# Two gathers under way instead of three for the first part's blocks

## The chip, the cores and the metric

The kernel runs on one core of a Trainium2 chip. The metric is the device time of one execution in microseconds (us). The profile and the trace come from one profiled execution of the kernel before.

## The reference, cut to what matters

The input x is 4 sequences of 2048 tokens, 256 features each, all in float32. Four residual layers follow one another, each on a layer norm of x:

```
x = x + delta_rule_attention(norm(x))          # short convolutions, a recurrence over the tokens, 16 heads
x = x + mixture_of_experts(norm(x))            # 32 experts, 8 of them chosen for each token, and a shared one
x = x + state_space_scan(norm(x))              # a recurrence over the tokens, 16 states
x = x + quantized_linear(norm(x))              # blocks of 32 quantized to a grid of 6 bits, 256x256 matmul
```

In the second layer each token's result is the weighted sum of its 8 experts' rows:

```
gathered = take_along_axis(outs_t, topk_idx[:, :, None], axis=1)
final = (gathered * topk_w[:, :, None]).sum(1)
```

## The kernel before

The tokens are cut into 16 blocks (NB) of 512 rows (128 tokens of each of the 4 sequences). A block has 4 columns (NC) of 128 rows, one row a partition. The work has three phases that overlap.

The first phase runs the attention and the routing of all blocks. For each token it writes 8 copies (TOPK) of the normalized row to DRAM, one to each chosen expert's region of `scr_xs`. POOL issues these scatters at line 904, 128 rows of 1 KB each, with one under way at a time.

The second phase runs the experts over tiles of 256 rows: SP loads a tile's rows (`xt`, 256 KB) and its expert's weights (`wr`, 384 KB), TensorE turns and multiplies, ScalarE and VectorE do the gate (VectorE's product `h` is line 1799), and the ScalarE queue stores the result (`scr_ys<-y`, 256 KB). The blocks are split into a first part, blocks 0 to 10 (FIRST = 11), and a second part, blocks 11 to 15. The tiles of the first part are all done before the third phase starts on the first part's blocks. The 111 tiles of the second part are done in between the third phase's work on the first part's blocks: in the loops of TensorE, ScalarE and VectorE a counter called `share` deals out nine tile steps to each block. When the loop has passed block 9 (FIRST - 2), the rest of the tiles follow at once.

The third phase goes block by block. For each column POOL gathers the 8 expert rows of 128 tokens: 8 indirect DMAs at line 923, each of 128 rows of 1 KB (128 KB), from `scr_ys` into `yg`, a ring of 6 columns (NG). VectorE adds the 8 rows to the residual, weighted (`combine`, line 1851). Then come the scan of the third layer and the quantized matmul of the fourth. In VectorE's program order the columns 0 and 1 of block i+2 are combined at the end of the turn of block i, the columns 2 and 3 of block i+1 early in its turn, and the tile steps stand between them, so that a combine that waits holds back the tile steps behind it.

On POOL the gathers of all columns are issued in order. Three kinds of wait stand before them. At blocks 0 and 11 POOL waits until the part's tiles are all stored (`s_ys`). From column 6 on it waits until the ring has room (`s_comb`). And before each gather it waits until an earlier gather has landed (`s_yg`, four semaphores in turn): for the blocks of the first part the gather three places earlier, for those of the second part the one two places earlier. So up to three gathers, or up to two, are under way at a time. There are 11 x 32 = 352 gathers in the first part and 5 x 32 = 160 in the second.

Of the kernel before, what the change touches and what calls it, by code (L numbers as in the profile page):

```python
# [92 lines left out]
def network_kernel(nc, x, wproj, wo, wdelta, wb_state, wgate, wc_state, wshared, wexp, wquant, sel,  # L93
# [4 lines left out]
    FIRST = NB * 11 // 16  # L98
# [9 lines left out]
    with ExitStack() as ctx:  # L108
# [786 lines left out]
        @block.gpsimd  # L895
        def _(pool):
            for i in range(NB):
                pool.wait_ge(s_idx, i + 1)
                for c in range(NC):
                    for k in range(TOPK):  # L900
                        sent = (NC * i + c) * TOPK + k
                        if sent:
                            pool.wait_ge(s_scat, 16 * sent)
                        nc.gpsimd.indirect_dma_start(  # L904
                            xs[int(i >= FIRST)][:, :], bass.IndirectOffsetOnAxis(idx[:, i % NR, c, k:k + 1], 0),
                            xn_r[:, i % NR, c, :], None).then_inc(s_scat, 16)

            pool.wait_ge(s_idx_y, NB)
            fetched = 0
            for i in range(NB):  # L910
                h = int(i >= FIRST)
                if i in (0, FIRST):
                    for n in range(NY):
                        pool.wait_ge(s_ys[n], 16 * (-(-(sum(NTH[:h + 1]) - n) // NY)))
                for c in range(NC):
                    n = NC * i + c
                    if n >= NG:
                        pool.wait_ge(s_comb, n - NG + 1)
                    for k in range(TOPK):
                        landed = fetched - (3 if i < FIRST else 2)  # L920
                        if landed >= 0:
                            pool.wait_ge(s_yg[landed % 4], 16 * (landed // 4 + 1))
                        nc.gpsimd.indirect_dma_start(  # L923
                            yg[:, n % NG, k, :], None,
                            ys[h][:, :], bass.IndirectOffsetOnAxis(idx_y[:, i, c, k:k + 1], 0))\
                            .then_inc(s_yg[fetched % 4], 16)
                        fetched += 1
# [1080 lines left out]
```

## Time and profile before

| | us |
|---|---|
| median of 3 runs | 3275.16 |
| lowest and highest of the 3 | 3269.39, 3280.84 |
| profiled execution, its own time | 3278.32 |
| span of the trace in it | 3276.5 |
| first gather of the first part issued, from the span's start | 2298.1 |
| first gather of the second part issued | 2929.1 |

The third phase fills the last 978 us of the span. Times in the rows count from the start of the span. In the rows PE is TensorE, PEld its weight loads, DVE VectorE, ACT ScalarE, POOL GpSimd and SP SyncE. A gather counts as busy on POOL only while it is issued; its landing is the time from the start of its issue until its data is in place, of which the trace has a part of the gathers.

### The profile page before, as it was taken

What the parts mean: (1) busy time and instruction counts of PE and PEld (TensorE: products, weight loads), DVE (VectorE), ACT (ScalarE), POOL (GpSimd) and SP (SyncE); (2) the same over time, 40 slices, a digit from 0 to 9 for tenths busy, and PEclk for the clock granted to TensorE, in tenths of its full rate; (3) what the DMA queues carried; (4) which work ended last, traced back from release to release, by engine and by line L of the source; (5) the groups of instructions that cost most, each with busy time, mean ns of one, the idle gap of its engine ahead of it and who ended that gap; (6) DMA issues with size and microseconds to landing.
All of it is one profiled execution on the core that took longest, in us unless ns stands there. A gap on an engine that the chain in (4) does not pass through costs nothing.

```text
span 3276.5 us, 109894 instructions
## 1 busy us (share of the span) xinstructions
PE 2606.7 (80%) x46188; PEld 1965.5 (60%) x46188; DVE 2133.2 (65%) x4701; ACT 1577.3 (48%) x2635; POOL 1056.3 (32%) x1028
## 2 busy tenths in 40 slices
PE   4568888788888887887799999999888888874354
PEld 2345555565555565655578888888766666652232
DVE  3878998889998988886332222222257676785665
ACT  5445545555556554541334444444464646552232
POOL 0000333323333333233222111110456665545660
PEclk8778988888888888886799999999899999997676
DMA  7000111111111111321479999999877777743331
GB/s 260 8 10 25 48 63 63 60 61 63 61 55 56 53 64 63 140 71 54 133 255 338 341 344 338 343 332 322 297 253 240 245 243 244 238 147 97 98 97 28
DMA packets 240352, 511.81 MB, mean 156 GB/s; under 512 B 38771, under 2 KB 63861, under 8 KB 239733
## 3 DMA queue, kind: packets, MB, share of 16 engines
q1 hardware_dynamic: 133396, 270.32, 24.9%
q0 software_dynamic: 49152, 134.28, 12.9%
q10 hardware_dynamic: 57312, 100.16, 8.4%
q8 instruction: 368, 6.03, 0.8%
q14 instruction: 124, 1.01, 0.1%
HBM read 303.82 MB, written 200.80 MB: 154 GB/s over the span
## 4 chain that ended last, share of the span: by engine, by line
DMA 59%; PE 17%; issue 9%; DVE 6%; SPq 5%; POOL 3%; ACT 2%; POOLq 0%; DVEq 0%; ACTq 0%
DMA scr_xs<-xn_r,idx 37%; DMA yg<-scr_ys,idx_y 20%; PE ps L638 7%; PE ps L646 3%; POOL yg L923 3%; PE ps L627 2%; SPq L875 1%; SPq L868 1%; DVE tmp L1499 1%; DMA xt<-scr_xs 1%; DVE tu L1502 1%; PE ps L390 1%; DVE conv L1423 1%; SPq L878 1%; SPq L871 1%
## 5 line engine op out<-in xcount | busy, mean ns | idle before, releaser
L904 POOL DMA_INDIRECT scr_xs<-xn_r,idx x512 | 537.5, 1050 | 1714.7 <-DMA scr_xs<-xn_r,idx 1388.7
L923 POOL DMA_INDIRECT yg<-scr_ys,idx_y x512 | 518.6, 1013 | 429.6 <-DMA yg<-scr_ys,idx_y 284.2
L638 PE MATMUL ps<-xT,wr 128*128 128x256 f32 x2544 | 612.7, 384 | 0.0
L1799 DVE TENSOR_TENSOR h<-sg,ps 128x256 f32<-128x256 f32 x318 | 132.7, 420 | 647.6 <-ACT sg L1157 646.8
L638 PEld LDWEIGHTS ps<-xT,wr 128*128 128x128 f32 x2544 | 467.2, 193 | 65.3 <-issue 12.9
L646 PE MATMUL ps<-wr,h 128*128 128x256 f32 x1272 | 330.9, 383 | 41.8 <-ACT y L968 28.0
L1851 DVE SCALAR_TENSOR_TENSOR x<-yg,wsel,x 128x256 f32<-128x256 f32 x512 | 247.5, 486 | 154.4 <-DMA yg<-scr_ys,idx_y 135.0
L1157 ACT ACTIVATE sg<-ps 128x256 f32<-128x256 f32 x318 | 122.3, 385 | 375.6 <-PE ps L638 374.5
L646 PEld LDWEIGHTS ps<-wr,h 128*128 128x128 f32 x1272 | 241.5, 191 | 81.2 <-issue 32.9
L968 ACT ACTIVATE y<-ps 128x512 f32<-128x512 f32 x318 | 189.9, 597 | 185.2 <-PE ps L646 185.2
L460 PE MATMUL ps<-sq,w_proj 128*128 128x512 f32 x512 | 250.9, 627 | 4.0 <-ACT raw L1009 1.5
L1502 DVE TENSOR_TENSOR tu<-tu,tmp 128x60 f32<-128x60 f32 (+14 forms) x480 | 243.0, 506 | 16.5
L968 ACT ACTIVATE xT<-ps 128x512 f32<-128x512 f32 x382 | 224.9, 595 | 56.0 <-PE ps L377 30.4
L1499 DVE TENSOR_TENSOR tmp<-tu 128x60 f32<-128x60 f32 (+14 forms) x480 | 241.2, 502 | 13.4
L390 PE MATMUL ps<-nq,kne 32*32 32x64 f32 x8192 | 184.2, 253 | 79.5 <-issue 42.3
L390 PEld LDWEIGHTS ps<-nq,kne 32*32 32x32 f32 x8192 | 164.7, 130 | 100.8 <-issue 68.5
L627 PE MATMUL ps<-identity,xt 128*128 128x128 f32 x1272 | 195.9, 277 | 23.7 <-DMA xt<-scr_xs 23.5
L1423 DVE SCALAR_TENSOR_TENSOR conv<-raw,conv_w,conv 128x512 f32<-128x512 f32 x288 | 194.8, 744 | 17.2 <-ACT raw L1009 17.2
L627 PEld LDWEIGHTS ps<-identity,xt 128*128 128x128 f32 x1272 | 159.5, 143 | 63.4 <-DMA xt<-scr_xs 23.4
L420 PEld LDWEIGHTS ps<-r_sb,tt 32*32 32x32 f32 x8192 | 128.2, 145 | 104.1 <-DVE r_sb L1516 62.6
L420 PE MATMUL ps<-r_sb,tt 32*32 32x16 f32 x8192 | 135.7, 206 | 61.0 <-DVE r_sb L1516 37.5
L500 PE MATMUL ps<-xT,w_shared 128*128 128x512 f32 x256 | 148.1, 709 | 38.4 <-DVE oT L1643 37.8
(232 smaller groups left out, 4064.3 us busy)
## 6 DMA issues: line engine op xcount, KB each, us to landing
wr<-in_wexp SPq DMA_DIRECT2D x318, 384.0 KB, 4.8
xt<-scr_xs SPq DMA_DIRECT2D x318, 256.0 KB, 4.5
scr_ys<-y ACTq DMA_DIRECT2D x318, 256.0 KB, 4.6
scr_xs<-zeros SPq DMA_DIRECT2D x128, 256.0 KB, 3.1
x_in<-in_x SPq DMA_DIRECT2D x64, 128.0 KB
x_res<-in_x SPq DMA_DIRECT2D x64, 128.0 KB
scr_xs<-xn_r,idx POOLq DMA_INDIRECT x512, 3.4
scr_x<-x_res SPq DMA_DIRECT2D x16, 512.0 KB
```

The source lines that it names most:

```text
L390: last = pe.matmul(ps[quad(q), AP + g, b * 128 + e * 64:b * 128 + e * 64 + 64], kne[quad(q), e, g, at], nq[quad(q), i % 2, :, g, at], star ...
L420: last = pe.matmul(ps[quad(q), RU, D + u * HD:D + (u + 1) * HD], tt[quad(q), c // 2, :, (c % 2) * H + u], r_sb[quad(q), u * HD:(u + 1) * H ...
L460: last = pe.matmul(ps[:, bank, :], w_proj[:, k, w, g * P:(g + 1) * P], xT[:, k, :], start=k == 0, stop=k == G - 1)
L627: last = pe.transpose(ps[:, bank, k * TILE + r * P:k * TILE + (r + 1) * P], xt[:, t % NX, r, k * P:(k + 1) * P], identity[:])
L638: last = pe.matmul(ps[:, bank, half * TILE:(half + 1) * TILE], wr[:, t % NW, at:at + EI], xT2[:, t % NH, k, :], start=k == 0, stop=k == G - 1)
L646: last = pe.matmul(ps[:, bank, r * D:(r + 1) * D], h2[:, t % NH, r * P:(r + 1) * P], wr[:, t % NW, 2 * G * EI:], start=True, stop=True)
L904: nc.gpsimd.indirect_dma_start(xs[int(i >= FIRST)][:, :], bass.IndirectOffsetOnAxis(idx[:, i % NR, c, k:k + 1], 0), xn_r[:, i % NR, c, :], ...
L923: nc.gpsimd.indirect_dma_start(yg[:, n % NG, k, :], None, ys[h][:, :], bass.IndirectOffsetOnAxis(idx_y[:, i, c, k:k + 1], 0))\
L968: nc.scalar.activation(dst, src, func, **more).then_inc(s_xe[bank], 1)
L1499: sT.did(V.tensor_tensor(part, tu[:, :, j + 1:, j:j + 1].broadcast_to([P, 2, rows, j]), tu[:, :, j:j + 1, 0:j].broadcast_to([P, 2, rows, j ...
L1502: sT.did(V.tensor_tensor(tu[:, :, j + 1:, 0:j], tu[:, :, j + 1:, 0:j], part, ALU.add))
L1851: last = V.scalar_tensor_tensor(row, yg[:, n % NG, k, :], wsel[:, i, c, k:k + 1], row, ALU.mult, ALU.add)
```

## The change

The number of gathers under way becomes two for all blocks. Before gather n, POOL waits for the landing of gather n - 2 in both parts; before the change it was n - 3 in the first part.

```
--- before.py
+++ after.py
@@ -917,7 +917,7 @@
                     if n >= NG:
                         pool.wait_ge(s_comb, n - NG + 1)
                     for k in range(TOPK):
-                        landed = fetched - (3 if i < FIRST else 2)
+                        landed = fetched - 2
                         if landed >= 0:
                             pool.wait_ge(s_yg[landed % 4], 16 * (landed // 4 + 1))
                         nc.gpsimd.indirect_dma_start(
```

## Rows read from the trace of the kernel before

**Rows 1.** The page's chain of work that ended last, by engine and line.

```profile
DMA 59%; PE 17%; issue 9%; DVE 6%; SPq 5%; POOL 3%; ACT 2%; POOLq 0%; DVEq 0%; ACTq 0%
DMA scr_xs<-xn_r,idx 37%; DMA yg<-scr_ys,idx_y 20%; PE ps L638 7%; PE ps L646 3%; POOL yg L923 3%; PE ps L627 2%; SPq L875 1%; SPq L868 1%; DVE tmp L1499 1%; DMA xt<-scr_xs 1%; DVE tu L1502 1%; PE ps L390 1%; DVE conv L1423 1%; SPq L878 1%; SPq L871 1%
```

**Rows 2.** Line 923, the first part's gathers: their issues, idle time before them, landing.

```profile
L923 POOL DMA_INDIRECT yg<-scr_ys,idx_y x352: 940/947/1991, 2298.1 to 2902.1; - x176
...
  DMA yg<-scr_ys,idx_y: 192.9, 173
  issue: 57.7, 176
...
  DVE x L1851: 2.3, 2
...
  DVE x L1851: 49.4, 6
...
DMA to landing us min/median/max: 2.7/4.2/7.8
```

**Rows 3.** Line 923, the second part's gathers, the same view.

```profile
L923 POOL DMA_INDIRECT yg<-scr_ys,idx_y x160: 941/947/1966, 2929.1 to 3199.9; - x160
...
DMA to landing us min/median/max: 2.7/2.8/3.8
```

**Rows 4.** Timeline of VectorE: combines of columns 8, 40, 42 with 43, and 44.

```profile
2455.60 2.04 DVE L1851 SCALAR_TENSOR_TENSOR x<-yg,wsel,x 128x256 f32<-128x256 f32 x4
...
2905.04 2.04 DVE L1851 SCALAR_TENSOR_TENSOR x<-yg,wsel,x 128x256 f32<-128x256 f32 x4
...
2914.93 8.37 DVE L1851 SCALAR_TENSOR_TENSOR x<-yg,wsel,x 128x256 f32<-128x256 f32 x16
...
2946.60 4.23 DVE L1851 SCALAR_TENSOR_TENSOR x<-yg,wsel,x 128x256 f32<-128x256 f32 x8 [0.34 <-DMA yg<-scr_ys,idx_y]
```

**Rows 5.** All that VectorE waited for from 2420 to 2920 us: total, times, longest.

```profile
DVE h L1799 <- ACT sg L1157: 124.8, 43, 7.5
```

**Rows 6.** Timeline of POOL where the second part begins: start, duration, idle before.

```profile
2902.14 1.28 POOL L923 DMA_INDIRECT yg<-scr_ys,idx_y  x1 [0.30 <-issue]
2929.13 0.94 POOL L923 DMA_INDIRECT yg<-scr_ys,idx_y  x1 [25.71 <-DMA scr_ys<-y]
```

**Rows 7.** The chain in order of time, early gathers: start, us, what.

```profile
2299.35 7.18 DMA yg<-scr_ys,idx_y
2306.54 0.26 issue
2306.80 5.76 DMA yg<-scr_ys,idx_y
```

**Rows 8.** Busy time of the engines, granted clock, DMA share and GB/s by stretch.

```profile
2298.00:2348.00 50.00, 42.84 (x206) 36.42 (x205) 12.42 (x29) 19.32 (x39) 25.47 (x27) 0.93 0.91 309
2348.00:2904.00 556.00, 476.09 (x2764) 374.00 (x2765) 372.40 (x781) 320.07 (x558) 326.92 (x326) 0.95 0.75 243
2930.00:3200.00 270.00, 117.94 (x700) 74.06 (x700) 176.23 (x342) 77.91 (x127) 164.56 (x160) 0.73 0.34 97
```

**Rows 9.** Line 923 from 2290 to 2350 us, the first 28 gathers: landing.

```profile
DMA to landing us min/median/max: 3.9/5.6/6.2
```

**Rows 10.** Line 904, the scatters from 1750 to 2250 us: landing.

```profile
DMA to landing us min/median/max: 3.7/5.0/7.1
```

**Rows 11.** Line 904, the scatters from 400 to 1600 us: landing.

```profile
DMA to landing us min/median/max: 2.4/2.9/5.2
```

**Rows 12.** Stretches of those scatters, columns as in rows 8.

```profile
400.00:1600.00 1200.00, 974.01 (x30967) 686.96 (x30966) 1014.86 (x2370) 602.70 (x909) 377.82 (x354) 0.84 0.19 65
1750.00:2250.00 500.00, 492.50 (x2582) 428.64 (x2581) 127.22 (x233) 239.29 (x484) 92.00 (x94) 1.00 0.98 338
```

More of the change, by code:

```diff
@@ L919, in _ @@
                     for k in range(TOPK):
-                        landed = fetched - (3 if i < FIRST else 2)
+                        landed = fetched - 2
                         if landed >= 0:
```

## The prediction

> **What bounds the kernel now.** I read the chain of waits first [rows 1]. Two kinds of DMA make up 57% of it: the scatters of the first phase, which the change does not touch, and the gathers into `yg`, 20% of 3276.5 us, some 655 us. The third phase lasts 978 us (2298.1 to 3276.5), so in most of it a gather that lands is the next thing on the chain.
>
> Next comes the gathers' own line, one stretch for each depth. In the first part, with three under way, 352 gathers are issued between 2298.1 and 2902.1 us [rows 2]: 604.0 / 351 = 1.72 us a gather. In the second part, with two, 160 are issued between 2929.1 and 3199.9 [rows 3]: 270.8 / 159 = 1.70 us. The equal periods hide different landings: median 4.2 us in the first part against 2.8 in the second. The windows show what goes with that: DMA engines 0.75 to 0.91 busy in the first part, 0.34 in the second [rows 8].
>
> Then: who waits for whom. POOL idled 192.9 us for gathers to land and only 2.3 us for room in the ring [rows 2]. So the gathers run as fast as their depth allows, and VectorE does not hold them back. VectorE, for its part, waited for gathers 6 times, 49.4 us, in the first part [rows 2], but from 2420 to 2920 us its waits name only ScalarE's gate [rows 5]. So after the first columns the blocks go at the pace of the tile steps. Column 8 is combined at 2455.60 and column 40 at 2905.04 [rows 4]: 449.4 us for 8 blocks, 56.2 us a block, which is 1.756 us for each of its 32 gathers. The gathers at 1.72 are only just quicker. At the end of the part they are ahead: the last was issued at 2902.14, and POOL then idled 25.7 us for the last tiles to be stored [rows 6].
>
> **The change part by part.** No instruction is added or removed: the same 512 gathers and waits stand in the same order. What moves is one condition on 352 gathers: n now waits for n - 2. Behind a waiting gather only later gathers stand on POOL; behind those, VectorE's combine, and behind a combine in VectorE's order the tile steps, hence TensorE, ScalarE, and the loads and stores of the tiles.
>
> *The slack.* The second part began at 2929.1, that is 631.0 us after the first gather, or 1.793 us for each of 352. A period p above that delays the second part by 352 p - 631.0. The tiles do not add to it: in VectorE's order the last tile step comes before column 42's combine, so their stores end while columns 42 and 43 are still being gathered. VectorE will reach column 44 later against its gather than now, since the work between columns 43 and 44 lies between 2923.3 (2914.93 + 8.37) and 2946.60 [rows 4], most of it busy; but in the second part VectorE waits for most columns, so this lag is absorbed. The rest, 347.4 us from 2929.1 to the end, stays.
>
> *The period.* From a landing to the next issue takes 0.26 us [rows 7]. With two under way and even landings the period is (landing + 0.26) / 2. At the second part's 2.8 that is 1.53, where 1.70 is measured; the rest is unevenness. No row shows two under way beside the tiles' traffic, so I bound it.
> - Lower bound: the second part's 1.70 us [rows 3], the same gathers under lighter load. 352 x 1.70 = 598 us, less than 631: nothing is lost.
> - Upper bound: each place of the three is now used for 3 x 1.72 = 5.16 us. If that stays, p = 2.58: 352 x 2.58 - 631.0 = +277 us.
>
> Between them the question is how much of a landing is the gathers' own queue, which shrinks, and how much is other traffic. The scatters tell: always one under way, 128 rows of 1 KB too. At a DMA share of 0.19 they land in 2.9 us, at 0.98 in 5.0 [rows 10 to 12]. Gathers, three deep at a share of 0.91, land in 5.6 [rows 8, 9]. So the load alone takes a single transfer to 5.0, and two more companions cost about 0.6, one of them 0.3. In the whole first part the excess over light load is 4.2 - 2.8 = 1.4 against 5.6 - 2.8 = 2.8, half; so I take half of 0.3, and the landing with two becomes 4.05. Under load p = (4.05 + 0.26) / 2 = 2.16.
>
> The load also thins out. A block brings the same nine tiles, whose own pace takes 56.2 us; in that time 56.2 / 2.16 = 26.0 gathers go. The other 6.0 run while VectorE stands in a combine and the tiles stand with it, at the second part's 1.70: 10.2 us. A block then takes 66.4 us, p = 2.07.
>
> Sum: 352 x 2.07 = 728.6; less 631.0 is +97.6 us. On the profiled execution's own 3278.3 that is 3375.9; it stands 3.2 above the median of the runs shown (3275.16), so the forecast for a median is 3373 us, 3.0% slower.
>
> The Trainium skill has a price for such a transfer: "DMA: Bandwidth & Descriptors", section "Anatomy of one DMA — SWDGE (gpsimd) path", gives a DMA issued by GpSimd a fixed 2.0 us plus its bytes over 436 GB/s. An estimate from it is 2.3 us for 128 KB, whatever else runs, and two under way would then go at 1.28 us each, with nothing lost. The trace differs: 2.8 us at light load and 4.2 beside the tiles [rows 2, 3].
>
> **The rivals.**
> *Mild, 3302 to 3350 us.* If more of the landing is the gathers' own queue, it falls to 3.5, halfway to light load: p = 1.88 under load, 29.9 gathers in a block's 56.2 us, 2.1 more at 1.70, 59.8 us a block, 352 x 1.87 - 631.0 = +27, 3302 us. For it: bunched landings. Against: the scatters at 5.0 with nothing beside them in their queue.
>
> *Heavy, above 3429 us.* If the load does not thin out and the landing stays at 4.2, p = 2.23 throughout: +154, 3429; at the upper bound it is 3552. TensorE's clock could help it: it was granted 0.95 while TensorE was busy 476 of 556 us, and 0.73 at 118 of 270 [rows 8]. A thinner first part could get the lower grant. At 0.73 the 476 us become 619, with the 80 us of idle 699, still under the 729 of the gathers; a lower grant would begin to count.
>
> *No loss, or faster.* The landing falls with the depth because the gathers' row of the DMA engines is always backlogged and gets a fixed share of turns. Then leaving out the third changes no period: 1.72 stays under 1.756, and the time is 3275. This decides if p stays under 1.793. If the landing fell to the light 2.8, p could be 1.53 even beside the tiles, VectorE's 49.4 us of early waits would shrink with the first 64 gathers, 64 x (1.72 - 1.53) = 12 us, and the time would be 3263, faster. Against both: 5.0 us for a lone scatter under load [rows 10]. The Trainium skill speaks for the first: "DMA: Bandwidth & Descriptors", section "Queues, rings and completion order", says that an engine goes round the queue rows that have work, one packet a turn; a row that always has work would keep its pace at either depth. The trace bears it out little, since the lone scatter had nothing ahead of it in its own row and still took 5.0 us.
>
> **How the numbers follow.** The forecast (p from 2.0 to 2.23, 3350 to 3429 us) gets 0.55, the mild case 0.22, the heavy 0.14, no loss 0.06, faster 0.03. The likeliest is 3373. The range, 3298 to 3440, takes in the forecast and the mild case whole with a few us on either side; it leaves out no loss and faster (0.09) and what of the heavy case lies above 3440, some 0.11. A difference of 0.3% (10 us) is about what a measurement can tell from no change. Slower gets 0.91, same 0.06, faster 0.03.
>
> **What would show it.** Right: the first part's line has 352 gathers at 2.0 to 2.2 us each; landing falls only to about 4; POOL idles for landings far more than 193 us; VectorE's waits name `yg` again about once a block, some 10 us each; the 25.7 us before the second part are gone and it begins near 3027; from there to the end it is still about 347 us. DMA share in the first part falls to about 0.65. Wrong: a landing near 3 us with the period under 1.79 (no loss), or TensorE's clock lower and VectorE waiting for the gate rather than for `yg` (the heavy case by another way).

## The result, and the profile after

The changed kernel takes 3395.15 us (median of 8 runs, 3381.78 to 3399.40) against 3273.53 for the kernel before (median of 8). The ratio is 1.0365, with a 95% interval of 1.0344 to 1.0386: some 120 us slower. The forecast was 3373 us, with a range of 3298 to 3440.

Line 923 of the changed kernel, the first part's gathers and then the second part's (the fields as in [rows 2, 3]: issue duration, first and last start, idle before, landing):

```profile
L923 POOL DMA_INDIRECT yg<-scr_ys,idx_y x352: 940/947/1956, 2291.3 to 3045.0; - x176
...
  DMA yg<-scr_ys,idx_y: 373.0, 287
...
  issue: 25.4, 64
...
DMA to landing us min/median/max: 2.7/3.4/6.8
...
L923 POOL DMA_INDIRECT yg<-scr_ys,idx_y x160: 941/947/1979, 3047.7 to 3320.1; - x160
```

The first part's gathers now take (3045.0 - 2291.3) / 351 = 2.147 us each, where they took 1.72 [rows 2]. POOL idles 373.0 us for landings, up from 192.9, while the median landing has come down from 4.2 to 3.4 us. The second part's gathers, which the change does not touch, keep their pace: (3320.1 - 3047.7) / 159 = 1.71.

The timeline of POOL at the border of the two parts:

```profile
3045.04 0.95 POOL L923 DMA_INDIRECT yg<-scr_ys,idx_y  x1 [0.30 <-DMA yg<-scr_ys,idx_y]
3047.69 0.95 POOL L923 DMA_INDIRECT yg<-scr_ys,idx_y  x1 [1.70 <-DMA yg<-scr_ys,idx_y]
```

The 25.71 us for which POOL stood there waiting for the tiles' stores [rows 6] are gone; a gather's landing ends this wait too. From the first gather to the second part are now 3047.69 - 2291.3 = 756.4 us, where there were 631.0: +125.4. The first gather happened to start 6.8 us earlier, and from 3047.69 to the end of the span (3396.6) are 348.9 us, where there were 347.4. 125.4 - 6.8 + 1.5 = 120.1 us, which is the whole difference of the two spans. That sum is bookkeeping and comes out in any case; what it tells is that the loss lies ahead of the second part.

What VectorE waited for from 2444 to 3040 us (total, times, longest), and its timeline over one block of the changed kernel:

```profile
DVE x L1851 <- DMA yg<-scr_ys,idx_y: 115.2, 17, 13.3
DVE h L1799 <- ACT sg L1157: 100.2, 30, 7.6
```

```profile
2763.57 4.26 DVE L1851 SCALAR_TENSOR_TENSOR x<-yg,wsel,x 128x256 f32<-128x256 f32 x8 [3.08 <-DMA yg<-scr_ys,idx_y]
2767.75 0.41 DVE L1799 TENSOR_TENSOR h<-sg,ps 128x256 f32<-128x256 f32 x1
2781.43 4.24 DVE L1851 SCALAR_TENSOR_TENSOR x<-yg,wsel,x 128x256 f32<-128x256 f32 x8 [13.27 <-DMA yg<-scr_ys,idx_y]
```

Where VectorE named only ScalarE's gate [rows 5], gathers now come first. It stands twice in each block, at columns 2 and 3 (here 3.08 and 13.27 us), and in between it does a single tile step. The blocks' pace follows: column 8 is combined at 2476.42 and column 40 at 3023.91, 547.5 us for 8 blocks, 68.4 us a block against 56.2 [rows 4]. These 8 blocks make 98 of the 125.4 us; the rest arises before column 8, which is combined 185.1 us after the first gather (2476.42 - 2291.3) where it was 157.5 (2455.60 - 2298.1 [rows 4]).

The windows of the changed kernel (columns as in [rows 8]), first the first part from 2341 us on, then two blocks, each cut into the stretch in which columns 1 and 2 are gathered and the one in which columns 3 and 0 are:

```profile
2341.00:3047.00 706.00, 523.51 (x2898) 404.68 (x2896) 387.41 (x812) 330.49 (x575) 336.60 (x332) 0.87 0.62 198
...
2723.30:2763.30 40.00, 33.22 (x202) 27.15 (x204) 25.84 (x46) 24.44 (x43) 16.95 (x16) 0.96 0.75 243
2763.30:2793.60 30.30, 18.13 (x88) 12.46 (x89) 14.38 (x38) 7.79 (x13) 15.65 (x16) 0.73 0.43 127
2793.60:2832.60 39.00, 32.23 (x198) 26.31 (x196) 25.94 (x45) 24.44 (x43) 16.07 (x17) 0.98 0.76 248
2832.60:2860.90 28.30, 18.95 (x88) 12.57 (x88) 14.35 (x38) 7.79 (x13) 15.97 (x17) 0.74 0.45 138
```

The DMA share has fallen from 0.75 [rows 8] to 0.62, but not evenly. While the tiles move it is 0.75 to 0.76, and 16 gathers take 40.0 or 39.0 us; while VectorE stands, the tiles stand with it, the share is 0.43 to 0.45, and 16 gathers take 30.3 or 28.3 us. TensorE's granted clock, a mean over each stretch, goes up and down with it: 0.96 to 0.98 in the one half, with TensorE busy 33.2 of 40.0 us, and 0.73 to 0.74 in the other, with 18.1 of 30.3.

### The profile page after: what moved, and what is told of

Read it like the earlier page. It is cut to its first block, busy times and chain, and to the rows that moved or that the text cites. A ratio compares the mean times of both kernels' runs of the same rounds, so it can differ in the third digit from the quotient of the medians.

```text
span 3396.6 us, 109894 instructions
## 1 busy us (share of the span) xinstructions
PE 2641.8 (78%) x46188; PEld 1982.3 (58%) x46188; DVE 2133.9 (63%) x4701; ACT 1578.1 (46%) x2635; POOL 1060.6 (31%) x1028
## 4 chain that ended last, share of the span: by engine, by line
PE 29%; DMA 28%; DVE 22%; issue 11%; SPq 5%; ACT 3%; POOL 1%; POOLq 0%; DVEq 0%; ACTq 0%
DMA yg<-scr_ys,idx_y 27%; PE ps L638 7%; DVE tmp L1499 5%; DVE tu L1502 5%; PE ps L390 4%; DVE conv L1423 4%; PE ps L646 3%; PE ps L420 2%; PE ps L627 2%; PE ps L468 2%; PE ps L500 2%; PE ps L476 2%; SPq L868 1%; SPq L875 1%; PE ps L511 1%
## 5 line engine op out<-in xcount | busy, mean ns | idle before, releaser
L627 PEld LDWEIGHTS ps<-identity,xt 128*128 128x128 f32 x1272 | 159.9, 143 | 59.9 <-DMA xt<-scr_xs 19.5
L500 PE MATMUL ps<-xT,w_shared 128*128 128x512 f32 x256 | 146.4, 702 | 32.7 <-DVE oT L1643 32.2
```

The costliest lines, as they stand in the source:

```text
L627: last = pe.transpose(ps[:, bank, k * TILE + r * P:k * TILE + (r + 1) * P], xt[:, t % NX, r, k * P:(k + 1) * P], identity[:])
```

## The experiments

The theory: a gather lands late because of the tiles' traffic; the landing, shared by the gathers under way, is the period; and a longer period costs only what exceeds the tile steps' own pace and the slack at the end of the part. Its rivals: the landing is mostly the gathers' own queue; a lost place costs the same at every gather; the cost is one fixed price a transfer. Every kernel below is the kernel before with the edit shown. Times are compared with runs of the kernel before on the same chip.

**One under way in the first part (d1).** The strongest dose of the same change.

```
-                        landed = fetched - (3 if i < FIRST else 2)
+                        landed = fetched - (1 if i < FIRST else 2)
```

> One gather under way in the first part. Theory: the period is landing plus 0.26; the tiles' traffic thins out further, so the landing lies between 3.0 and 3.7 us, the period between 3.3 and 4.0: 352 x 3.6 - 631 = 640 us slower, 3910 (3800 to 4050). Rival (landing is mostly the gathers' own queue, in proportion to their number): landing near 2.0 to 2.2, period little above 2.15, 3400 to 3500.

Measured in one run: 3904.58 us, against 3279.05 before. The first part's line 923 and its window in d1:

```profile
L923 POOL DMA_INDIRECT yg<-scr_ys,idx_y x352: 944/944/1956, 2302.0 to 3553.0; - x176
...
DMA to landing us min/median/max: 2.6/2.8/6.9
```

```profile
2352.00:3554.00 1202.00, 532.97 (x2908) 413.86 (x2906) 393.15 (x823) 331.83 (x577) 337.37 (x340) 0.72 0.38 118
```

The period is (3553.0 - 2302.0) / 351 = 3.564 us. For three, two and one under way it is 1.72, 2.15 and 3.56. So the gathers do not keep their pace when fewer are under way, and the rival in which leaving one out changes no period is refuted; so is the one by which a lone gather would land in 2.0 to 2.2 us. With a single one the period less the 0.26 us of the next issue is about the mean landing: 3.30 us (the trace's 352 landings average 3.24), where the median is 2.8. The median tells too little of it: the late landings, up to 6.9 us, pull the mean up by nearly half a microsecond.

**The tiles' traffic cut, at depth two and three (lean2, lean3).** In both, the second part's tiles load a quarter of each row and of each expert's weights, with as many loads as before; the experts compute on what is left in the buffers. (Cut: each load takes its first `some` elements.)

```
+                some = 2 * D if h == 0 else D // 2
...
+                some = EW if h == 0 else EW // 4
...
-                        landed = fetched - (3 if i < FIRST else 2)
+                        landed = fetched - 2          # lean2; lean3 keeps the line
```

> The changed kernel (two under way throughout), in which the second part's tiles load a quarter of their rows and of their experts' weights, so that those experts compute on what is left in the buffers; the number of loads and of all other instructions is the same. Theory (the traffic of the tiles makes the landing long): the DMA share in the first part falls to about 0.5, the landing to about 3.2, the period to 1.75 to 1.85, so nearly the whole loss is gone: 3270 to 3310. Rival (fixed cost of one transfer, or the gathers' own queue): period stays at 2.15, 3380 to 3400.

> The kernel before (three, then two under way) with the same lean loads as lean2: the second part's tiles load a quarter of their rows and weights, and compute on what is left in the buffers. Theory: the blocks still go at the tile steps' 56 us; only the first columns' gathers get quicker: 3250 to 3275. The difference lean2 - lean3 is the cost of the depth at low traffic: under 40 us by the theory, about 120 us by the rival that a lost place costs the same at any load.

Measured: lean2 3291.70 us, ratio 1.0042 (1.0022 to 1.0062); lean3 3253.09, ratio 0.9921 (0.9891 to 0.9951). Line 925 of lean2 (two lines were added ahead of it) and its window in the first part, then who waited for line 925's gathers in lean3, its window, and its combines of columns 8 and 40:

```profile
L925 POOL DMA_INDIRECT yg<-scr_ys,idx_y x352: 940/946/2001, 2291.0 to 2934.1; - x176
...
DMA to landing us min/median/max: 2.7/3.0/5.7
```

```profile
2341.00:2934.00 593.00, 494.13 (x2839) 384.19 (x2838) 382.43 (x801) 323.66 (x564) 331.92 (x323) 0.93 0.50 154
```

```profile
  DVE x L1853: 8.0, 3
```

```profile
2336.00:2842.00 506.00, 439.89 (x2563) 344.34 (x2562) 344.21 (x721) 290.49 (x508) 311.45 (x316) 0.95 0.56 169
```

```profile
2423.80 2.04 DVE L1853 SCALAR_TENSOR_TENSOR x<-yg,wsel,x 128x256 f32<-128x256 f32 x4
...
2874.71 2.04 DVE L1853 SCALAR_TENSOR_TENSOR x<-yg,wsel,x 128x256 f32<-128x256 f32 x4
```

Same depth, same instructions, less traffic: the period goes from 2.147 to (2934.1 - 2291.0) / 351 = 1.832 us, and two under way cost 39 us (3291.7 - 3253.1) instead of 120. A rival would be that the lean loads make the tile steps themselves faster. They do not: a block of lean3 takes (2874.71 - 2423.80) / 8 = 56.4 us, as before the change. So most of the loss hangs on the bytes that the tiles move beside the gathers, and the rival by which the period stays at 2.15 us is refuted. The 39 us that are left, against a forecast of under 40, are made up of two parts: 352 x 1.832 is still 14 us over the 631.0, and lean3 is itself 26 us below the kernel before. VectorE's waits for gathers are down to 8.0 us in it, from 49.4 [rows 2], all of them in the first columns.

**Where the loss arises (early2, mid2, late2).** Two under way in blocks 0 and 1, in blocks 2 to 8, or in blocks 9 and 10 alone.

```
+                        landed = fetched - (3 if 2 <= i < FIRST else 2)                              # early2
+                        landed = fetched - (2 if 2 <= i < FIRST - 2 or i >= FIRST else 3)            # mid2
+                        landed = fetched - (3 if i < FIRST - 2 else 2)                               # late2
```

> Two gathers under way in blocks 0 and 1 alone, three in blocks 2 to 10. Theory (the landing under the tiles' traffic, divided by the depth, is the period, and only what exceeds the slack counts): the first 64 gathers go at about 2.3 us as in the changed kernel instead of 1.83, 30 us later; VectorE waits for each of these columns, holding the tile steps back, and later blocks go at the tiles' 56 us and give nothing back: 20 to 30 us slower than before. Rival (a lost place costs the same at every gather, 122 us over 352): 64 x 0.35 = 22 us slower. Second rival (the chain makes it up later, as the gathers with three are quicker than the tiles): under 10 us.

> Two under way in blocks 2 to 8 alone, three in blocks 0, 1, 9 and 10 (second part as before). Theory: each of these 7 blocks goes at the changed kernel's 68.4 us instead of 56.2, 85 us in all, less a few us of lead; VectorE holds the tile steps back, so the tiles' stores end late as well and the 25.7 us before the second part are not used up: 70 to 85 us slower than before. Together with two in blocks 0 and 1 (23) and two in blocks 9 and 10 (none) that makes 93 to 108, less than the 121 of the whole change, because alone the last blocks are covered by slack that the whole change has already spent. Rival (costs add up block by block): 121 - 23 - 0 = 98 us.

> Two under way in blocks 9 and 10 alone, three in blocks 0 to 8. Theory: the last 64 gathers go at about 2.0 to 2.1 us instead of 1.72, some 22 us later in all; that fits into the 25.7 us for which POOL waits for the last tiles' stores anyway, and into the lead of the gathers over VectorE: no change, within 8 us. Rival (each gather's delay counts, wherever it stands): 64 x 0.35 = 22 us slower.

Measured, by the ratios: early2 1.0078 (1.0056 to 1.0100), or +26 us of 3274.7; mid2 1.0253 (1.0226 to 1.0280), or +83 us of 3267.2; late2 1.0002 (0.9984 to 1.0019), no change. The border of the parts on POOL's timeline, in late2 and then in early2:

```profile
2937.13 0.95 POOL L923 DMA_INDIRECT yg<-scr_ys,idx_y  x1 [0.31 <-issue]
2939.97 0.95 POOL L923 DMA_INDIRECT yg<-scr_ys,idx_y  x1 [1.89 <-DMA yg<-scr_ys,idx_y]
```

```profile
2909.81 0.94 POOL L923 DMA_INDIRECT yg<-scr_ys,idx_y  x1 [0.30 <-issue]
2944.98 0.94 POOL L923 DMA_INDIRECT yg<-scr_ys,idx_y  x1 [34.23 <-DMA scr_ys<-y]
```

In late2 the late gathers have used up POOL's idle time at the border, and the time has not changed: a rival by which each gather's delay counts wherever it stands gave 22 us here, well outside the interval. In early2 that idle time is still there (34.23 us) and yet the run is slower: the first columns were late for VectorE, which held the tile steps back, and neither was made up later. (In mid2 19.5 us of it are left.) The 26 us of early2, with 18 to 33, do not tell the theory's 20 to 30 from the rival's 22; they refute only that the chain makes the delay up. The three add up to 109 us (26 + 83 + 1) against 120 for the whole. The theory wanted a gap, since the last blocks are free only as long as the slack is unspent, but the intervals of these runs are each 6 to 9 us wide on either side, so the gap of 11 us is not shown. Nor does mid2 settle it: 83, with 74 to 92, lies in the theory's 70 to 85 and under the rival's 98, but the 98 is itself the rest of three measured times (121 - 23 - 0; by the ratios it is 120 - 26 - 1 = 93).

**More under way (d4, all3, all4, all6).** Four in the first part alone; three, four and six in both parts, six with eight landing semaphores.

```
+                        landed = fetched - (4 if i < FIRST else 2)     # d4
+                        landed = fetched - 3                           # all3
+                        landed = fetched - 4                           # all4
+                        landed = fetched - 6                           # all6
```

> Four under way in the first part. Theory: after the first columns the blocks go at the tile steps' 56 us, which the gathers with three already keep; only the first 64 gathers, for which VectorE waits, get quicker (1.83 to about 1.5 us): 5 to 20 us faster, no more. Rival (the gathers' period sets the whole first part, in proportion to one over the depth): 352 x 0.4 = 140 us faster, down to the tile steps' pace. Second rival (own queue full at three): no change.

> Three under way in both parts. Theory: in the second part VectorE waits for gathers 85.7 us in all with two under way, the landing is 2.8 us at light load, so that three give (2.8 + 0.26) / 3, below the 1.25 us that an issue takes; the period falls from 1.70 to about 1.35, 160 x 0.35 = 56 us at most; the blocks then go at VectorE's and ScalarE's own chain: 20 to 55 us faster than before. Rival (own queue: a third gather adds nothing): no change.

> Four under way in both parts. Theory: the first part gains 5 to 20 us in its first columns; in the second the issue on POOL (1.25 us) bounds the gathers already with three, so it is within 10 us of the kernel with three in both parts plus what four gain in the first part: 25 to 70 us faster than before.

> Six under way in both parts, on eight landing semaphores instead of four. Theory: the issue on POOL (1.25 us) and, after the first columns, the tile steps' 56 us set the time already with four: 0 to 15 us faster than with four in both parts (3196), from the first columns. Rival (landings still set the gathers' period with four): 20 us or more faster than with four.

Measured: d4 0.9955 (0.9939 to 0.9971), 15 us faster; all3 0.9822 (0.9801 to 0.9844), 58 us faster; all4 0.9740 (0.9714 to 0.9766), 85 us faster; all6 0.9744 (0.9716 to 0.9772), as all4. What POOL's gathers waited for in the second part, in all3 and then in all4:

```profile
L923 POOL DMA_INDIRECT yg<-scr_ys,idx_y x160: 940/948/1834, 2929.7 to 3143.7; - x160
...
  issue: 46.3, 145
  DMA scr_ys<-y: 27.3, 1
  DMA yg<-scr_ys,idx_y: 5.4, 12
```

```profile
L923 POOL DMA_INDIRECT yg<-scr_ys,idx_y x160: 940/952/1352, 2910.6 to 3119.5; - x160
...
  DMA scr_ys<-y: 54.3, 1
  issue: 48.4, 159
...
  DVE x L1851: 24.4, 7
```

The second part's period falls from 1.70 to (3143.7 - 2929.7) / 159 = 1.346 with three, where POOL still waits 5.4 us for landings, and to (3119.5 - 2910.6) / 159 = 1.314 with four, where it no longer waits for them at all: 0.95 us of issue at the median and 0.30 between issues are what is left. That is why six add nothing to four. In d4 the first part gains little, since there the tile steps set the pace, as before the change: POOL ends the part with 54.1 us of waiting for their stores, up from 25.7 [rows 6].

Two of the expectations were too low: 20 to 55 us for all3, where 58 was measured (51 to 65), and 25 to 70 for all4, where it was 85 (77 to 94). They left room for VectorE's and ScalarE's own chain to hold up the second part once the gathers are quicker. It did not with three: the gathers there take 214.0 us instead of 270.8 [rows 3], and the whole 56.8 us reach the end. The kernel with four under way in both parts beats both kernels of this study, and it is one number away from them.

## Why the prediction was right

**The bound.** The gathers ran as fast as their depth allowed, and the blocks at the tile steps' pace just above it. Both hold: four under way give only 15 us (d4), and with two VectorE's waits turn to `yg` in every block.

**The slack.** The forecast let only 352 p - 631.0 count. In the changed kernel this holds: the wait at the border now ends with a gather's landing, what follows takes 348.9 us against 347.4, and late2 shows that a delay inside the slack is free. It is no general rule. In early2 p is (2909.81 - 2289.1) / 351 = 1.768, so that 352 p = 622 us and nothing should be lost; the run is 26 us slower, since there the tile steps, held back by VectorE's early waits, carry the delay to the border. The slack at the end of the part covers late gathers of the last blocks, not early ones.

**The period.** Here the size was off: 2.147 us instead of 2.07; the first part takes 756.4 us and not 728.6, which is 28 us of the 125.4. The term is the block: 26.0 gathers at 2.16 us, under load, and 6.0 at 1.70. Measured over the two blocks shown, 16 gathers go at (40.0 + 39.0) / 32 = 2.47 us and 16 at (30.3 + 28.3) / 32 = 1.83. The landing under load was forecast well: in the two loaded stretches (2723.3 to 2763.3 and 2793.6 to 2832.6 us) it has these medians, where 4.05 was taken. The 3.4 of the whole part mixes them with the 2.8 to 2.9 of the other halves.

```profile
DMA to landing us min/median/max: 2.7/4.0/6.1
```

```profile
DMA to landing us min/median/max: 2.7/3.6/5.4
```

What failed is the formula: half of (landing + 0.26) holds for even landings, and it was fed with a median. For the whole part it gives 1.83 by the median of 3.4 and 2.00 by the mean of the trace's 176 landings, 3.75; 2.147 is what came out. What is left beyond the mean goes with landings as uneven as 2.7 to 6.8 us: a gather waits for the one two places ahead even if the next has landed, so a landing that comes early gains nothing. That this is all of the rest was not tested by itself. The prediction had the gap in the second part (1.53 by the formula, 1.70 measured [rows 3]) and left it out of the loaded stretch.

That the total came out so near is in part luck. The loaded stretch was taken to last the tile steps' whole 56.2 us; it lasts some 40, as a part of VectorE's work on a block, 14.4 us of it, falls into the other half. With the measured split, 16 and 16, the forecast periods would have given 16 x 2.16 + 16 x 1.70 = 61.8 us a block; with the forecast split, 26.0 and 6.0, the measured periods would have given 75.2. The two errors work against each other: 66.4 was forecast, 68.4 measured.

**Load or own queue.** The forecast took nine tenths of the landing's excess over light load for other traffic and a tenth (0.15 of 1.4 us) for one gather less in the own queue. lean2 bears that out for the load: fewer bytes beside the gathers give back two thirds of the loss at an unchanged depth. The own queue can be told apart in the traces. For each gather of the first part with a landing in the trace, this table takes the share of the 16 DMA engines' time that packets of all other queues took between its issue and its landing, and gives the median landing (and the number of gathers); it is worked out from the packets' times, and no view shows it.

| other queues' share | one (d1) | two (changed) | three (before) |
|---|---|---|---|
| under 0.05 | 2.75 (225) | 2.76 (60) | 2.77 (11) |
| 0.05 to 0.35 | 2.97 (35) | 2.99 (29) | 2.98 (9) |
| 0.35 to 0.55 | 3.76 (33) | 4.03 (44) | 4.04 (30) |
| 0.55 and over | 4.53 (59) | 5.21 (43) | 5.29 (38) |

At like traffic the landing is nearly the same with two as with three under way, at most 0.1 us less, so the forecast's 0.15 was small enough to do no harm; it goes with the other queues' traffic. With one under way it is another 0.3 and 0.7 us less in the two heavier rows.

**The thinner load.** Forecast at a DMA share of 0.65, measured 0.62, and seen in the windows as two halves of each block. The waits were expected once a block, some 10 us; they are two, together 115.2 us over some 8.7 blocks, 13 us a block.

**The rivals.** No loss, or faster: refuted, by the result and by d1's 3.56 us. The rule on turns between queue rows (the Trainium skill, "DMA: Bandwidth & Descriptors", section "Queues, rings and completion order") would have kept the pace only for a row that always has work; the pace fell with each gather taken away, and no run here shows what the row held meanwhile. The page's price of an estimated 2.3 us for such a transfer (the Trainium skill, "DMA: Bandwidth & Descriptors", section "Anatomy of one DMA — SWDGE (gpsimd) path") was not reached by any gather here, even singly: 2.6 us was the least in d1, 2.8 the median.

Heavy: it wanted the load not to thin out, at 2.23 us a gather; the DMA share fell to 0.62, and a gather took 2.147. TensorE's clock did fall, to 0.73 in half of each block, but in a half in which the tile steps wait behind VectorE's combine. VectorE's waits for the gate, 100.2 us in 30 times, are no longer than before the change (124.8 in 43 [rows 5], over 500 us instead of 596), so nothing shows that the clock set the time; no run held it fixed.

Mild: it wanted a landing of 3.5 us under load. The 3.4 of the whole part looks like it, but in the two loaded stretches it is 4.0 and 3.6, and even the second, at 3.6, went at 39.0 / 16 = 2.44 us a gather and not at the 1.88 that the formula gave.

## What to carry to other kernels

A chain of small transfers with a fixed number under way went here at the mean landing divided by that number, plus what uneven landings add, as long as this is above the pace at which they can be issued; take the landing from the stretch in which the chain runs, beside its real traffic, and its mean rather than its median. A longer period cost nothing up to the pace of what runs beside it: work out that pace first (here 1.756 and 1.793 us a gather), then ask how far above it the new period lies. Idle time at the end of the chain covers only a delay that arises late (late2), not one that holds other work back early (early2). And if the issuing engine waits for landings, more under way is a cheap thing to try: here one number was worth 85 us.

## What the runs showed of the hardware that was not expected

In the changed kernel the mean granted clock goes up and down within each block: 0.96 to 0.98 over the stretches in which TensorE is busy 33.2 of 40.0 and 32.2 of 39.0 us, 0.73 to 0.74 over those in which it is busy 18.1 of 30.3 and 19.0 of 28.3.

The landing of a gather in the first part depended on the other queues far more than on its own: medians of 2.75 to 2.77 us with one, two or three under way where the others take under 0.05 of the DMA engines, and 4.53 to 5.29 where they take 0.55 or more.

With four or six under way a gather of 128 rows of 1 KB costs POOL 1.31 us at light load. 0.95 of it is the issue itself at the median and 0.30 the gap to the next; some issues take longer, up to 1.35 us, which makes up the rest. In all4 POOL then waits for no landing at all.
